# Cross-attention with image tokens: a fourteen-step pipeline replaced by a modulo schedule of ten steps, the gram at the front of each step

## The diff under test

The order of the work is rewritten on all engines. Ten steps a body instead of fourteen; the last gram pair, the last sums and values, the turn of the statistics and their chain on VectorE go into the next body, output chunks 2 to 4 into the one after that. The gram of pair p stands right behind the score pair p+1 (and the sums). One bank each for projection and output, scores, spread, and values instead of two to four; the low parts of the exponentials (`e_lo`) and of `att` are all made by GpSimd; `e_lo` has 2 buffers instead of 3, `expT` 5 instead of 6. Queries and stores go chunk by chunk, and the maxima have a semaphore of their own. The drain is two further bodies with parts left out.

```diff
+        spread_ps = bank[1]
         score_ps = bank[2:4]
+        value_ps = bank[3][:, 0:TOK]
+        max_ps = bank[2][0:HEADS, 0:TOK]
...
             def load_maxima(h):
                 after(sp, "mthi_done", h, 1, 1)
-                sp.dma_start(stack[R_MAX:R_MAX + 1, ...], mT_hi[:, :]).then_inc(s["stack_loaded"], 16)
+                sp.dma_start(stack[R_MAX:R_MAX + 1, ...], mT_hi[:, :]).then_inc(s["max_loaded"], 16)
                 after(sp, "mtlo_done", h, 1, 1)
-                sp.dma_start(stack[R_MAX + 1:R_STACK, ...], mT_lo[:, :]).then_inc(s["stack_loaded"], 16)
+                sp.dma_start(stack[R_MAX + 1:R_STACK, ...], mT_lo[:, :]).then_inc(s["max_loaded"], 16)
...
# SyncE, one body
+                        if c < KC - 1:
+                            after(sp, "s_done", g, KC * TT, (KC + c) * TT + 1)
+                        else:
+                            after(sp, "st_done", g, PAIRS, PAIRS)
+                        load_queries(c)
...
+                queries(4)
                 if nb is not None:
                     load_maxima(g + 1)
                 if tb is not None:
-                    store(g - 1)
+                    store(g - 1, 1)
...
# TensorE
             def st_pair(g, b, p):
                 if p == 0:
                     after(pe, "stack_loaded", g, STACKED, STACKED)
-                after(pe, "exp_done", g, PAIRS, max(p - 1, 0))
+                    after(pe, "max_loaded", g, MAXIMA, MAXIMA)
+                if p == PAIRS - 2:
+                    after(pe, "last_loaded", g, 16 * 3, 16 * 3)
+                after(pe, "exp_done", g, PAIRS, p - 1)
...
             def out_chunk(h, c, q=None):
                 if c == 0:
                     after(pe, "attlo_done", h, KC, KC)
+                after(pe, "fin_done", h, KC, c)
+                if q is not None:
+                    after(pe, "qlo_done", q[0], KC, q[1])
...
# TensorE, one body (project, score: group g+1; st, gram, sums: g;
# image: g-1; output: g-1 for chunks 0 and 1, g-2 for 2 to 4)
+                st(0)
+                gram_pair(g - 1, tb, PAIRS - 1)
+                project(0)
+                st(1)
+                sums_and_values(g - 1, tb, KC - 1)
+                gram(0)
+                score(0, 0)
+                output(2, 1)
+                score(0, 1)
+                st(2)
+                gram(1)
+                project(1)
+                turn_stat(g - 1)
+                st(3)
+                sums(0)
+                gram(2)
+                score(1, 0)
+                output(3, 2)
+                score(1, 1)
+                st(4)
+                gram(3)
+                project(2)
+                st(5)
+                sums(1)
+                gram(4)
+                score(2, 0)
+                output(4, 3)
+                turn_weights(g - 1)
+                score(2, 1)
+                image(0)
+                st(6)
+                gram(5)
+                image(1)
+                project(3)
+                image(2)
+                st(7)
+                sums(2)
+                gram(6)
+                score(3, 0)
+                image(3)
+                project(4)
+                image(4)
+                score(3, 1)
+                st(8)
+                gram(7)
+                score(4, 0)
+                output(0, KC)
+                score(4, 1)
+                st(9)
+                sums(3)
+                gram(8)
+                turn_max(g + 1)
+                output(1, KC)
...
# VectorE, the parts that changed in kind
-            def exp_rest(g, p):
-                after(dve, "ehi_done", g, PAIRS, p + 1)
-                lo_part(e_lo[:, p % EBUF, :, :], expT[0:T, p % RING, :, :], e_hi[:, p % EBUF, :, :])\
-                    .then_inc(s[f"elo_done{p}"], 1)
...
# GpSimd
+            def att_rest(h, c):
+                after(pool, "atthi_done", h, KC, c + 1)
+                pool.tensor_tensor(att_lo[:, c, :], att[:, c, :], att_hi[:, c, :].bitcast(F32), ALU.subtract)\
+                    .then_inc(s["attlo_done"], 1)
```

More of the change, by code:

```diff
@@ L196, in build @@
             vip_copied vrow_done vblk_done setup_link jmask_done""".split()
-        names += [f"elo_done{p}" for p in range(PAIRS)]
+        names += [f"{n}{c}" for n in ("res_loaded", "out_stored") for c in range(KC)]
         s = {n: sem(n) for n in names}
@@ L207, in build, with schedule, batch, one @@
         IDENT = 2
-        CONSTS = IDENT + B + 1 + 3 + (1 + 4) + (1 + 4 * B) + (1 + 2 + NIP + 2)
+        CONSTS = IDENT + B + 2 + 3 + (1 + 4) + (1 + 4 * B) + (1 + 2 + NIP + 2)
         KEYS = CONSTS + 4 * J * (B - 1)
         block = ctx.enter_context(nc.Block())
[L213 to L240, removed]
+        def schedule(body, between=None):
+            def batch(g):
+                return g // GB if 0 <= g < G else None
+            def one(g):
+                body(g, batch(g), batch(g + 1), batch(g - 1), 0 <= g - 2 < G)
+            one(0)
+            if between:
+                between()
+            one(1)
+            return one
+        STACKED = 16 * 3 * (KC - 1)
+        MAXIMA = 16 * 2
+        LOOPS = ((2, GB - 1), (GB + 1, G - 1))
+        def run(eng, body, between=None):
+            one = schedule(body, between)
+            for b, (start, stop) in enumerate(LOOPS):
+                with eng.Fori(start, stop) as g:
+                    body(g, b, b, b, True)
+                one(stop)
+                if b + 1 < B:
+                    one(stop + 1)
+            for g in (G, G + 1):
+                one(g)
         def pair_heads(p):
@@ L299, in _ @@
             sp.wait_ge(s["qlo_done"], KC)
-            load_queries(0, SPLIT)
-            load_queries(SPLIT, KC)
+            for c in range(KC):
+                load_queries(c)
             load_maxima(0)
@@ L315, in group @@
                 if tb is not None:
-                    load_residual(g - 1)
+                    load_residual(g - 1, 0)
+                    load_residual(g - 1, 1)
+                queries(0)
+                if two:
+                    store(g - 2, 2)
+                queries(1)
+                if tb is not None:
+                    load_residual(g - 1, 2)
+                if two:
+                    store(g - 2, 3)
+                queries(2)
+                if tb is not None:
+                    load_residual(g - 1, 3)
+                if two:
+                    store(g - 2, 4)
+                queries(3)
+                if tb is not None:
+                    load_residual(g - 1, 4)
+                    store(g - 1, 0)
+                queries(4)
                 if nb is not None:
[L320 to L323, removed]
                     load_maxima(g + 1)
                 if tb is not None:
-                    store(g - 1)
[L328 to L332, removed]
+                    store(g - 1, 1)
             def between():
                 sp.wait_ge(s["wolo_done"], 1)
-            schedule(sp, group, last, between)
+            run(sp, body, between)
+            for c in range(KC):
+                sp.wait_ge(s[f"out_stored{c}"], 16 * G)
+            sp.wait_ge(s["x_loaded"], 16 * (G + 1))
         @block.tensor
@@ L413, in q_chunk, with scores @@
                                k == 0, k == KC - 1)
                 mm.then_inc(s["q_done"], 1)
-            def scores(h, b, c):
+            def scores(h, b, c, t, bank_no=0):
                 after(pe, "qlo_done", h, KC, c + 1)
[L419 to L431, removed]
+                out = score_ps[bank_no][:, 0:SCOLS]
+                tok = slice(t * P, (t + 1) * P)
+                nc.tensor.matmul(out, q_hi[:, c, tok], kblk_lo[b][:, c, :], start=True, stop=False)
+                nc.tensor.matmul(out, q_lo[:, c, tok], kblk_hi[b][:, c, :], start=False, stop=False)
+                nc.tensor.matmul(out, q_hi[:, c, tok], kblk_hi[b][:, c, :], start=False, stop=True)\
+                    .then_inc(s["s_done"], 1)
@@ L433, in turn_max, with next_q, next_scores @@
+            def next_q(h, c):
+                after(pe, "qlo_done", h, KC, c)
+                if c <= 3:
+                    after(pe, "fin_done", h - 3, KC, c + 2)
+                q_chunk(h, c)
+            def next_scores(h, b, c, t):
+                after(pe, "s_read", h, KC * TT, c * TT + t)
+                if c == 0 and t == 0:
+                    after(pe, "mtlo_done", h, 1, 0)
+                scores(h, b, c, t)
             def turn_max(h):
@@ L496, in turn_weights, with spread @@
                 mm.then_inc(s["wT_done"], 1)
-            def spread(h, tb, c, banks):
+            def spread(h, tb, c):
                 if c == 0:
@@ L502, in spread @@
                     after(pe, "wtlo_done", h, 1, 1)
[L503 to L508, removed]
-                out = spread_ps[c % banks]
+                after(pe, "att_done", h, KC, c)
+                out = spread_ps
                 cols = slice(c * P, (c + 1) * P)
@@ L547, in _ @@
                     pe.wait_ge(s["kblk_done"], 2)
```

(259 more changed lines are left out.)

336 lines of the change are left out of this document (116 added, 220 removed).

## The computation

```python
# B, S, C = 2, 2048, 640; 20 heads of 32; 73 text tokens and 4 image tokens per batch; E = 1024
q   = heads(x @ W_q)
k_t, v_t   = heads(text @ W_k), heads(text @ W_v)
probs_t    = softmax(q @ k_t.T * attn_scale)
text_out   = probs_t @ v_t
k_ip, v_ip = heads(ip @ W_k_ip), heads(ip @ W_v_ip)
attn       = q @ k_ip.T * attn_scale
qsem       = l2norm(probs_t @ text)            # 1024 long for each token and head
sem        = qsem @ l2norm(ip).T
probs_ip   = softmax(attn + 0.5 * sem) * spatial_mask
out = (text_out + probs_ip @ v_ip) @ W_out + b_out + x
```

## Baseline

| | before |
|---|---|
| time, median of 3 | 798.47 us |
| profiled execution, its time | 798.32 us |
| profiled execution, its span | 796.5 us |
| PE busy | 731.8 us (92%) |
| DVE / ACT / POOL busy | 518.9 / 345.1 / 216.5 us |
| PE busy in 240 to 400 us | 154.70 of 160 us, granted clock 1.00 |
| PE busy in 700 to 750 us | 40.38 of 50 us, granted clock 0.70 |
| turn of the statistics (L488) in two groups in a row | 241.01 and 283.90 us |
| first score pair (L448) of the first group | 73.11 us |
| last wait of PE for the weights, ahead of L495 | 3.96 us, until 772.31 us |

### One profiled run, no edit

One profiled execution on the slowest core, in us unless ns is written; L12 is line 12 of the kernel. 1 busy time (PEld: TensorE's weight loads), 2 busy tenths in 40 slices (PEclk: granted clock), 3 DMA queues, 4 the chain that ended last, 5 costly groups with the idle time before them and its releaser, 6 DMA issues.

```text
span 796.5 us, 17017 instructions
## 1 busy us (share of the span) xinstructions
PE 731.8 (92%) x5700; PEld 600.2 (75%) x5700; DVE 518.9 (65%) x1287; ACT 345.1 (43%) x827; POOL 216.5 (27%) x206
## 2 busy tenths in 40 slices
PE   7895989999999999999999999999999999995976
PEld 7784748786878687878878787878687878873566
DVE  3623557586776768685768675776768685856553
ACT  2321545445453636253635454453626353543301
POOL 7311304232232414140414232322414140422100
PEclk9897959999999999999999999999999999996588
DMA  9899252738383645536464637383654545372011
GB/s 363 321 121 180 37 88 62 85 99 101 99 101 99 83 117 64 120 61 93 96 85 108 79 114 88 99 101 99 78 121 61 113 69 71 102 85 66 1 37 64
DMA packets 52352, 80.22 MB, mean 101 GB/s; under 512 B 7000, under 2 KB 39000, under 8 KB 51424
## 3 DMA queue, kind: packets, MB, share of 16 engines
q1 hardware_dynamic: 52320, 79.80, 52.6%
HBM read 36.07 MB, written 10.49 MB: 58 GB/s over the span
## 4 chain that ended last, share of the span: by engine, by line
PE 73%; DVE 15%; issue 6%; DMA 4%; ACT 1%; DVEq 1%; SPq 0%
PE bank L344 17%; PE bank L346 15%; PE bank L345 15%; PE bank L467 6%; PE bank L481 5%; DVE prod L869 5%; PE bank L428 3%; DMA w_tmp<-Wk_ip_dram 3%; PE bank L430 2%; PE bank L429 2%; PE bank L448 2%; DMA stack<-mT 1%; PE bank L542 1%; DVE q_lo L793 1%; DVE tmp L781 1%
## 5 line engine op out<-in xcount | busy, mean ns | idle before, releaser
L1147 POOL TENSOR_TENSOR e_lo<-expT,e_hi 73x512 fp32r<-73x512 f32 x138 | 182.9, 1325 | 492.2 <-ACT e_hi L620 473.9
L869 DVE TENSOR_TENSOR prod<-bank,expT 78x512 f32<-78x512 f32 x160 | 109.7, 686 | 86.0 <-PE bank L346 85.9
L670 ACT ACTIVATE expT<-bank 73x512 f32<-73x512 f32 x160 | 94.6, 591 | 97.1 <-PE bank L448 74.6
L344 PE MATMUL bank<-att_hi,wo_lo 128*128 128x256 f32 x400 | 117.5, 294 | 2.7 <-DVE att_lo L793 2.7
L344 PE MATMUL bank<-x_hi,wq_lo 128*128 128x256 f32 x400 | 116.2, 290 | 0.5 <-DVE q_lo L793 0.5
L345 PE MATMUL bank<-att_lo,wo_hi 128*128 128x256 f32 x400 | 115.8, 290 | 0.0
L346 PE MATMUL bank<-att_hi,wo_hi 128*128 128x256 f32 x400 | 115.6, 289 | 0.0
L345 PE MATMUL bank<-x_lo,wq_hi 128*128 128x256 f32 x400 | 114.9, 287 | 0.0
L346 PE MATMUL bank<-x_hi,wq_hi 128*128 128x256 f32 x400 | 114.6, 287 | 0.0
L620 ACT ACTIVATE e_hi<-expT 73x512 fp32r<-73x512 f32 x160 | 100.3, 627 | 3.2
L344 PE MATMUL bank<-e_hi,gram_lo 73*78 73x512 f32 x160 | 71.7, 448 | 23.0 <-DVE prod L869 21.4
(11 more groups left out here) (138 smaller groups left out, 1358.0 us busy)
## 6 DMA issues: line engine op xcount, KB each, us to landing
stack<-q_hi SPq DMA_DIRECT2D x32, 384.0 KB
x_in<-xT_dram SPq DMA_DIRECT2D x17, 640.0 KB, 5.1
y<-xT_dram SPq DMA_DIRECT2D x16, 640.0 KB, 4.6
yT_dram<-y SPq DMA_DIRECT2D x16, 640.0 KB, 4.0
stack<-q_hi SPq DMA_DIRECT2D x32, 256.0 KB
stack<-q_lo SPq DMA_DIRECT2D x16, 384.0 KB
stack<-q_lo SPq DMA_DIRECT2D x16, 256.0 KB
w_tmp<-Wk_dram SPq DMA_DIRECT2D x2, 1280.0 KB, 8.0
```

Source lines behind the costliest of these rows:

```text
L344: nc.tensor.matmul(out, w_lo, v_hi, start=start, stop=False)
L670: act.activation(expT[0:T, p % RING, :, :], st_ps[p % 2][0:T, :].rearrange("p (a s) -> p a s", a=2), ACT.Exp, scale=SCALE).then_inc(s["exp ...
L869: dve.tensor_tensor(prod[:, p % 2, :, :], gram_ps[0:UROWS, :].rearrange("p (a s) -> p a s", a=2), expT[0:UROWS, p % RING, :, :], ALU.mult) ...
L1147: pool.tensor_tensor(e_lo[:, p % EBUF, :, :], expT[0:T, p % RING, :, :], e_hi[:, p % EBUF, :, :].bitcast(F32), ALU.subtract).then_inc(s[f" ...
```

## Expected

TensorE was taken to bound the steady stretch; 798 - 12 (gram waits) + 38 (waits at group starts) + 15 (short waits) = 839 us, with the drain about equal. Predicted 838 us, range 804 to 876.

## Timing with the edit

New time over old: 1.128, so slower.

The kernel after takes 904.01 us (median of 4 runs, 901.14 to 907.38), the kernel before beside it 800.64 us (796.6 to 807.56). The ratio is 1.128, with a 95% interval of 1.118 to 1.138. In the profiled executions the spans are 899.4 and 796.5 us, 102.9 us apart.

What follows compares the result with a forecast made beforehand.

Steps and rivals of the forecast that it cites:

- Work of TensorE between the last score pair of a group and the first of the next: At each group's end, sums, values and gram (1.8 us), turn of the maxima and one output chunk (1.8 us): about 3.8 us.
- Low copy of the maxima: Before each next group: split at 2.6 us, low copy issued at 3.4, landing 2 to 3 us later, at about 6.
- Idle time of 2 to 3 us at each group's start: First score pair waits for both copies of the maxima, 2 to 3 us at 15 group starts: about 38 us added.
- Gram waits: TensorE's waits for VectorE's product, 21.4 us in the whole run, mostly go with a step between gram pairs: about 12 us saved.
- The step that failed first: the clock: If each TensorE wait also lowers the granted clock, the time goes towards 880 us; not in the sum.
- the sum of 839 us: Whole kernel: 798 less 12 (gram waits) plus 38 (group starts) plus 15 (short waits) gives 839 us.
- The second: 1 us a group for the single banks and the low part of att: In each group, single spread and projection banks and att's low part on GpSimd add short waits: 1 us, 15 us altogether.
- a drain called equal: After the last group, the drain was said to take about as long as before, adding nothing to the sum.
- The way to the other side: Copies land within the 3.8 us, only gram waits go: about 784 us; faster by over 1% had chance 0.13.

## Afterwards

### Why the direction was right and the size far too small

The prediction said 838 us, slower, because the first score pair of each group would wait 2 to 3 us for the copies of the maxima. The kernel took 904.0 us, against 800.6 us before. That wait came, and still the direction did not hang on it: without it the kernel was 8 to 9% slower than before. The main cause of the outcome is that each group now has up to six places where TensorE, with one bank where there were two and a fixed instruction order on each engine, arrives before what it needs: idle time rose from 1.4 to 6.0 us a group. Busy time rose from 41.4 to 44.0 us a group for the same matmuls, while the mean granted clock from 240 to 700 us fell from 0.99 to 0.95. The largest single one is the late maxima. With the maxima copied in the first group only the kernel took 864.6 us, 39.5 us less. The next is VectorE's two long stretches (the inverse square roots and x_lo, the low part of the input) ahead of the two operations that hand back the projection bank: with both cut short as well it took 835.1 us, another 29.5 us less. About 33 us are left against the kernel before. In the trace of that last run there stand the waits for q_lo, the weights, the copied scores and e_lo, and a drain 12 us longer than before (90.0 us against 77.9 us), into which the schedule has moved work of the groups; what each costs was not separated by a run.

Point by point:

- Work of TensorE between the last score pair of a group and the first of the next, said to be 3.8 us: it starts the one at 303.80 us and has nothing left at 308.02 us, about 3.9 us after the pair's end. Right.
- Low copy of the maxima, said to be issued 3.4 us after the last score pair and to land at about 6: it is issued about 4.2 us after that pair's end and lands at 6.7 us, so this step was 0.7 us short. ScalarE's x_hi, exponentials and e_hi stood ahead of the split, which I hadn't looked at; the landing of 2.45 us lay in the estimate of 2 to 3 us.
- Idle time of 2 to 3 us at each group's start, 38 us: 2.6 to 2.9 us, from the third group on. The size was right. As a price it was wrong both ways: with the wait gone, about 1.3 us of it reappeared as two stops that it had covered, and slower matmuls stood behind it that the term left out.
- Gram waits, said to fall by about 12 of 21.4 us: from 160 to 700 us those for VectorE's product fell from 11.5 us to nothing, as said. In the whole run idle time ahead of the first gram matmul fell from 23.0 to 1.0 us; much of the rest had lain in the drain before, where one such wait was 5.8 us, and the new drain has other waits in its place.
- **The step that failed first: the clock.** The prediction named it only as a way to 880 us and kept it out of the sum. In the 6 us after the wait the granted clock was 0.50 or 0.51 in three of thirteen groups, 0.72 in six and 1.00 in four. Busy time rose by 2.6 us a steady group, and by 32.8 us in the whole run (764.6 against 731.8 us), which the sum had at nothing. How much of it is the clock was not separated. With this and the next term at their measured sizes the sum of 839 us becomes about 898 us, by my estimate.
- **The second: 1 us a group for the single banks and the low part of att.** In the steady stretch all waits but those for the maxima come to 34.3 us in 540 us (11.7, 9.3, 6.0, 5.8 and 1.5 us), or 3.2 us a group; 0.5 us of that, the copied scores, was there before. The term was about 2.7 us, not 1, or 26 us too little over fifteen groups. I counted banks and did not walk the order of the other engines: on VectorE 2.5 us of roots stand ahead of the finish of output chunk 3, and 1.95 us of x_lo ahead of that of chunk 1; the low part of att makes no wait in this stretch.
- **The third: a drain called equal.** It is 88.5 us against 77.9 us from the start of group 16. Most of that is work that moved: 392 matmuls instead of 328, busy for 65.2 instead of 56.2 us, and the groups have that much less to do. Idle time is 1.6 us more, with thirteen stops of 0.36 to 2.21 us behind each other in the last 40 us, among them four of 0.97 us in a row where each image chunk waits for VectorE to empty the one spread bank. No run was made on the drain.
- The way to the other side, copies that land within the 3.8 us and a time of 784 us (786 us by its own terms): far off. With no later copies to wait for at all the kernel took 864.6 us.

After the result I made a like mistake once more: I took 6.1 us a group for the maxima (2.85 us of wait and 3.3 us of slower matmuls, read in one of the worst groups), and a group without their copies was 2.7 us shorter. The clock's share is uneven from group to group, and one stop hides others.

Whether a second projection bank, or the same VectorE work in another order, would have done the same as less VectorE work is open; no kernel with either was run. All eight banks are in use, and two halves of one bank are no way out by the Trainium skill, "PSUM — Partial Sum Buffer", section "PSUM bank collisions raise a hardware error", by which accesses of two engines have to be ordered by bank and quadrant, not by address; no run here shows such a collision.

### What to carry to other kernels

Before a modulo schedule gives up a second bank, walk each engine's order from the operation that fills the bank to the one that empties it: what stands in between (here 2.5 us of roots, 1.95 us of x_lo) can be added to the hand-over, however idle that engine is on average. Lead operations of a DMA that the next stage waits for, here the turn and split of the maxima, belong ahead of everything that isn't needed as soon. And price a stop of TensorE with the clock behind it, but don't add up waits that lie behind each other: taking away the longest uncovers the next.

### What the runs showed of the hardware

- Length of a stop alone doesn't tell what the clock does. In the kernel after with the maxima sooner a stop of 1.82 us left it at 1.00 in the next 6 us and one of 1.79 us, at the same place of another group, brought 0.72. Stops of 2.60 to 2.85 us brought anything from 0.50 to 1.00, and all thirteen of 3.45 to 3.78 us in the kernel before with its maxima held brought 0.66 or less for the next 5 us. Two short ones of 0.40 and 0.94 us within 2 us brought 0.65 in the next 4.9 us of the run with one Newton iteration, in eight of thirteen groups. The Trainium skill, "TensorE: Matmul & The Clock Gate", section "HAM oscillation — how this bites in real kernels", tells of a matmul loop that falls back to the half clock at each wait for a DMA; the stops of about 3.5 us agree with that, those of 1.7 to 2.9 us do so in part of the groups only. The two short ones are a fall without any wait for a DMA.
- VectorE's x_lo took 1902 ns in the mean after and 1479 ns before, at the same size, and one operation of 128x160 took 1165 ns in the mean where its like take about 320 ns. In the timeline it runs beside a GpSimd operation and ends just after it; of the kernel after:

```profile
332.45 1.28 DVE L1029 SCALAR_TENSOR_TENSOR fuse<-fuse,ips_older 128x160 f32<-128x160 f32 x1
```

```profile
332.26 1.28 POOL L1281 TENSOR_TENSOR e_lo<-expT,e_hi 73x512 fp32r<-73x512 f32 x1 [5.36 <-ACT e_hi L691]
```

  The GpSimd operation ends at 333.54 us and VectorE's at 333.73 us, 0.19 us later. By the Trainium skill, "SBUF — State Buffer", section "Who interferes with whom", where the shared port pair is a lock held for a whole instruction, a VectorE operation with two inputs from SBUF waits for a GpSimd operation that reads SBUF; the rows agree. The kernel before has the same (one operation of 1.45 us at 249.89 us beside e_lo at 249.86 us), so this operation is no part of the loss. The longer x_lo may be: it starts at 307.90 us, while GpSimd makes e_lo from 307.24 to 308.51 us, and takes 0.42 us more than before ahead of a hand-over of the projection bank. No run separated this.
